# Wide attention: values of eight key tiles in every second cycle, sixteen buffers of probabilities

**Profile.** How to read it: one execution, slowest core, us unless ns; L and a number is a source line. 1 busy time by engine, 2 the same in 40 slices (tenths; PEclk the granted TensorE clock), 3 DMA queues, 4 the chain that set the end, 5 groups by cost and what they waited for, 6 DMA issues and landing times. The chain is left out here.

```text
span 4464.5 us, 48203 instructions
## 1 busy us (share of the span) xinstructions
PE 3692.2 (83%) x15840; PEld 2140.2 (48%) x15840; DVE 2487.9 (56%) x5188; ACT 1544.3 (35%) x2501; POOL 307.1 (7%) x275
## 2 busy tenths in 40 slices
PE   5487787787797668888885798599999999999678
PEld 4354454454454444444444788344444444444278
DVE  3657647657647454345443555566666666666544
ACT  0232332333332313322232222244444444444323
POOL 0201101101101010010000000000000000000000
PEclk9697786797786756666666677599999999999755
DMA  0100000000000000000000000000000000000000
GB/s 21 57 3 3 5 3 3 5 3 3 5 3 0 1 27 4 4 7 4 4 2 14 3 0 0 6 1 1 1 1 1 1 1 1 1 1 1 6 5 9
DMA packets 16729, 24.41 MB, mean 5 GB/s; under 512 B 9562, under 2 KB 12827, under 8 KB 15941
## 3 DMA queue, kind: packets, MB, share of 16 engines
q1 hardware_dynamic: 16581, 22.65, 1.6%
HBM read 17.40 MB, written 1.05 MB: 4 GB/s over the span
## 5 line engine op out<-in xcount | busy, mean ns | idle before, releaser
L1320 DVE TENSOR_REDUCE wide_part<-psum 128x1 f32<-128x512 f32 x1024 | 659.3, 686 | 317.7 <-PE psum L1453 317.6
L1304 ACT ACTIVATE wide_probs<-psum 128x512 f32<-128x512 f32 x1024 | 555.7, 595 | 629.7 <-PE psum L1462 621.8
L1282 PE MATMUL psum<-wide_probs,X 128*64 128x512 f32 x2048 | 496.4, 606 | 0.0
L531 DVE TENSOR_REDUCE relative_part<-psum 128x1 f32<-128x512 f32 x512 | 343.7, 689 | 47.4 <-PE psum L879 18.4
L501 ACT ACTIVATE causal_probs<-psum 128x1024 f32<-128x1024 f32 x160 | 160.9, 1021 | 351.6 <-PE psum L1130 181.3
L501 ACT ACTIVATE X<-psum 128x1024 f32<-128x1024 f32 x128 | 131.0, 1023 | 435.8 <-PE psum L870 350.1
L531 DVE TENSOR_REDUCE causal_part<-psum 128x1 f32<-128x512 f32 (+2 forms) x320 | 192.9, 610 | 156.2 <-PE psum L1119 85.0
L1462 PE MATMUL psum<-wide_QL,KB 64*128 64x512 f32 x512 | 256.1, 500 | 0.0
L1461 PE MATMUL psum<-wide_QL,XS 64*128 64x512 f32 x512 | 255.3, 499 | 0.0
L1459 PE MATMUL psum<-wide_QH,XS 128*128 128x512 f32 x512 | 247.0, 482 | 0.0
L1452 PE MATMUL psum<-XS,wide_QH 64*128 64x512 f32 x512 | 231.4, 452 | 12.5 <-DVE wide_part L1320 11.8
(11 more groups left out here) (292 smaller groups left out, 7123.5 us busy)
## 6 DMA issues: line engine op xcount, KB each, us to landing
turn<-turns_dram SPq DMA_DIRECT2D x1, 4096.0 KB, 12.1
ids<-tokens_dram SPq DMA_DIRECT2D x1, 2048.0 KB
relative_values<-Vall SPq DMA_DIRECT2D x8, 256.0 KB, 2.7
rope<-rope_table_dram SPq DMA_DIRECT2D x1, 2048.0 KB, 7.7
causal_values<-Vall SPq DMA_DIRECT2D x8, 256.0 KB, 2.3
wsplit_full<-gated_up_dram SPq DMA_DIRECT2D x2, 724.0 KB, 7.2
tables_pe<-pe_table_dram SPq DMA_DIRECT2D x1, 1024.0 KB, 4.8
relative_w<-rel_rows_dram SPq DMA_DIRECT2D x16, 64.0 KB, 2.1
```

The source lines that it names most:

```text
L531: nc.vector.tensor_reduce(part[i.c % 2][:, i.x * CHUNKS + i.y:i.x * CHUNKS + i.y + 1], bank[:, 0:(i.x + 1) * P] if causal and i.y == i.c e ...
L1282: last = nc.tensor.matmul(m.bank(O_BANK)[g * W:(g + 1) * W, :], ops.values_of(i.g, i.x * GROUP + r), probs[(tile + r) % AHEAD], start=i.x ...
L1304: nc.scalar.activation(probs[n % AHEAD], m.bank(S0 + n % SBANKS), ACT.Exp).then_inc(exp_done, 1)
L1320: nc.vector.tensor_reduce(part[i.c % 2][:, i.x * CHUNKS + y:i.x * CHUNKS + y + 1], slot(n), axis=AX.X, op=ALU.max).then_inc(slot_free[n % ...
```

**Starting point.**

- time, median of 3 runs (lowest, highest): 4478.31 us (4473.14, 4491.1)
- the profiled execution: its own time, its span: 4466.3 us, 4464.5 us
- TensorE busy: 3692.2 us (83%)
- VectorE busy: 2487.9 us (56%)
- ScalarE busy: 1544.3 us (35%)
- GpSimd busy: 307.1 us (7%)
- mean granted clock of TensorE: 0.79
- wide attention: first to last exponential's start: 2885.4 to 4188.6 us

**Computes.**

```python
def _L1_attn_ref(v, WQ, WK, WV, Wout, bout):
    ...
    B, S, C = v.shape
    H = HEADS
    q = (v @ WQ).reshape(B, S, H, C)
    k = (v @ WK).reshape(B, S, H, C)
    val = (v @ WV).reshape(B, S, H, C)
    scores = jnp.einsum('bshc,bthc->bsth', q, k) * SCALE
    A = jax.nn.softmax(scores, axis=2)
    u = jnp.einsum('bsth,bthc->bshc', A, val).reshape(B, S, H * C)
    return u @ Wout + bout
```

**Patch.** Values are put in only in cycles with an odd index, eight tiles at a time, and the kernel has sixteen buffers of probabilities. Everything else keeps its place in the plan.

```diff
@@ -1152,6 +1152,7 @@
 SBANKS = 4
 JW = D + 2
 GROUP = 4
+VALUES = 8
@@ -1179,7 +1180,8 @@
         items += pieces[:1]
         done, k = divmod(s - 2, CYCLES)
         if has(done):
-            items.append(step("values", done, k))
+            if k % 2:
+                items.append(step("values", done, k // 2))
             if k == CYCLES - 1:
                 items.append(step("out", done))
         items += pieces[1:]
@@ -1272,17 +1274,17 @@
                 if i.kind == "values":
-                    tile = i.u * TILES + i.x * GROUP
-                    pe.wait_ge(exp_done, tile + GROUP)
+                    tile = i.u * TILES + i.x * VALUES
+                    pe.wait_ge(exp_done, tile + VALUES)
                     if i.x == 0 and i.u:
                         pe.wait_ge(outT_done, i.u)
-                    final = i.x == TILES // GROUP - 1
-                    for r in range(GROUP):
+                    final = i.x == TILES // VALUES - 1
+                    for r in range(VALUES):
                         g = r % groups
                         last = nc.tensor.matmul(m.bank(O_BANK)[g * W:(g + 1) * W, :],
-                                                ops.values_of(i.g, i.x * GROUP + r),
+                                                ops.values_of(i.g, i.x * VALUES + r),
                                                 probs[(tile + r) % AHEAD], start=i.x == 0 and r < groups,
-                                                stop=final and r >= GROUP - groups, skip_group_check=True)
+                                                stop=final and r >= VALUES - groups, skip_group_check=True)
@@ -1957,7 +1959,7 @@
-            probs = [m.sbuf(f"wide_probs{k}", [P, BANK], F32, c)[:] for k in range(8)]
+            probs = [m.sbuf(f"wide_probs{k}", [P, BANK], F32, c)[:] for k in range(16)]
```

**Predicted.** TensorE was taken to bound the wide attention. Two cycles were put at 3.91 + 1.2 = 5.11 against 4.38 us, 0.73 us more, 128 times 93 us, giving 4570 us, range 4525 to 4620.

**After the run.** New time over old: 1.0235, so slower.

| | before | after |
|---|---|---|
| time, median of 10 runs each (lowest, highest) | 4475.05 us (4457.77, 4491.1) | 4581.3 us (4560.98, 4596.48) |
| ratio, 95% interval | | 1.0235 (1.0211 to 1.0259) |
| span of the profiled execution | 4464.5 us | 4579.5 us |
| first to last exponential's start | 2885.4 to 4188.6: 1303.2 us | 2899.0 to 4302.5: 1403.5 us |
| mean granted clock of TensorE | 0.79 | 0.795 |

The kernel is slower by 106 us in the medians. In the two profiled executions the wide attention alone is longer by 1403.5 - 1303.2 = 100.3 us; it also began 13.6 us later, behind stages that the change doesn't touch.

The account below looks back on a forecast made before the run.

Parts of the forecast that it names:

- TensorE bounds the stage: Wide attention, about 2885 to 4190 us: TensorE busy for all 320 of 320 us, so each gap before a matmul adds time.
- The feared fall of the clock: TensorE in the wide attention: new gaps could lower its granted clock from 1.00 and make the kernel slower still; no size given.
- A cycle with eight tiles takes 3.91 us from pair to pair: Cycles with values: 2.19 us with four tiles plus 1.72 us for four more steps gives 3.91 us between the pairs.
- The second pair starts 1.2 us after the first in the other cycles: Cycles without values: the second pair waits until VectorE has reduced the first pair's first bank; 1.2 us, an estimate.
- the 93 us of the sum: Wide attention: two cycles take 5.11 against 4.38 us, 0.73 us more, 128 times, giving 93 us of added time.
- If the slot were free, the kernel would end 28 us earlier than before: Cycles without values: second pair starts after some 0.25 us, two cycles take 4.16 us, kernel near 4450 us; faster given 0.08.

**Why the prediction was right.**

The prediction named 4570 us, and 4581.3 us was measured, 106 us above the kernel before (ratio 1.0235, 1.0211 to 1.0259).

**The main cause.** In a cycle without values the second pair of pieces (the score matmuls that serve the row maximum alone) stands right behind the first, needs a PSUM bank that the first has just filled, and TensorE idles for 0.87 us until VectorE has reduced that bank. From the first pair to the second takes 1.25 us there and 3.91 us in a cycle with eight tiles, 5.16 us together where it was 4.38 in two cycles before, and 128 x 0.78 = 100 us is what the stage grew by (1303.2 to 1403.5 us). Experiments show it from three sides. With scores put between the two pairs, and the long blocks and sixteen buffers kept, the wait between them was gone, and the kernel was level with the one before (4475.28 us, ratio 0.9999, 0.9966 to 1.0033). With the pairs back to back but blocks of four and eight buffers as before, it took 4742.84 us (ratio 1.0577). With one reduction cut from 512 to 128 columns, pair to pair fell from 1.25 to 0.87 us and the time to 4529.51 us (ratio 1.0092).

Point by point:

- *TensorE bounds the stage, at a granted clock of 1.00, so a gap adds to the end.* It held: it was busy for all of 320 us before and idle for 25.25 us of 320 after, with the clock still at 1.00, the level of 2.4 GHz. The feared fall of the clock did not come.
- *A cycle with eight tiles takes 3.91 us from pair to pair.* The trace has 3.91.
- *The second pair starts 1.2 us after the first in the other cycles.* It was 1.25: the reduction began 0.42 us after the first pair, took 0.69 (its mean is 686 ns), and 0.14 us more went by until the matmul started. The prediction had halved the 1.29 us of two reductions to get 0.65 for one, but two in a row overlap; for the release it had put 0.12. So this term was a little too small, by the length of the reduction above all: 0.05 us, 128 times, is the 6 us between the 93 us of the sum and the 100 us of the trace.
- *If the slot were free, the kernel would end 28 us earlier than before.* The values' busy time fell by 27.7 us (496.4 to 468.7), which fits. But the kernel whose wait was taken away, by scores put between the two pairs, ended no earlier than the one before (ratio 0.9999), and its stage was shorter by 8 us, not 28. Its trace shows new costs of about that size: 0.08 us around each of 128 blocks of values, and 0.19 us in each of 64 cycles in which the next pair waits for VectorE in turn, 10 and 12 us. The changed order with a free slot was not run; all eight banks are in use (four for scores, three slots, one for the output).

The Trainium skill, TensorEngine Tiling (Array Packing), Key Properties, says that a change of tiling mode drains TensorE. The trace agrees in kind: a block of four tiles took 1.86 us from its first matmul to the pieces behind it where its four steps make 1.72, and with 128 blocks fewer the values' busy time fell by 27.7 us. The Trainium skill, Perfetto Trace Analysis, Optimization Strategy, reads the same gap, repeated through a stretch on the engine that should be saturated, as a possible lack of SBUF or PSUM for the next tile. The trace agrees: 125 gaps of 0.87 us, each ended by the release of a PSUM bank.

**What to carry to other kernels.**

Work placed between two users of the same few buffers is also the time in which the buffer is emptied: before it is moved, count how many buffers the work left behind will need back to back, and how long the other engine takes to free one. Merging blocks to save switches (27.7 us here) was worth less than one exposed wait per saved block (0.87 us each, 109 us). An engine busy for 58% of the time, as VectorE in this stage (185 of 320 us), can still set the pace through the latency of a single operation.

**What the runs showed of the hardware.**

Gaps of 0.87 us in each pair of cycles, some 8% of the time, left TensorE's granted clock at 1.00 through windows of 320 us each (busy 294.75). A wait that ended with a VectorE reduction cost about 0.15 us beyond it. The reduction that began at 3208.18 and takes 0.69 us was done near 3208.87, and the matmul that needed its bank started 0.14 us later, at 3209.01; in the kernel with a reduction of 128 columns (0.29 us, begun at 3309.85) it started 0.15 us after the end, at 3310.29. Reductions of 512 columns in a row started less than their own length apart: four took 2.63 us from first start to last end, where 4 x 0.69 would be 2.76.
